# A cross-attention and mixture-of-experts kernel whose block of engine programs ends without GpSimd's drain

### Which function is being tuned?

```python
def reference(x, ctx, ...):
    x = x + cross_attention(layernorm(x), ctx, ctx)      # 16 heads of 16, softmax over 154 keys
    x = x + moe(layernorm(x))
    return x

def moe(x):                                              # x: 2048 tokens x 256
    probs = softmax(x @ router_w.T)
    vals, idx = top_k(probs, 2)
    for e in range(8):
        w = sum(where(idx == e, vals, 0), axis=-1)
        out = out + w[:, None] * (gelu(x @ w1[e].T, approximate=False) @ w2[e].T)
    return out
```

### What does the change do?

The block is opened with `no_gpsimd_drain=True`. Where all engines leave the block, GpSimd no longer executes the instruction that drains its DMA queue; the engines still meet there by semaphores. The waits inside the programs are the same, among them the last one of GpSimd's program.

```diff
         dve_passed, pool_passed = sem("dve_passed"), sem("pool_passed")
 
-        block = ctx.enter_context(nc.Block())
+        block = ctx.enter_context(nc.Block(no_gpsimd_drain=True))
```

### What does the profiler show before the change?

How to read it: one execution, slowest core, us unless ns; L and a number is a source line. 1 busy time by engine, 2 the same in 40 slices (tenths; PEclk the granted TensorE clock), 3 DMA queues, 4 the chain that set the end, 5 groups by cost and what they waited for, 6 DMA issues and landing times.

```text
span 448.7 us, 8743 instructions
## 1 busy us (share of the span) xinstructions
PE 398.8 (89%) x2766; PEld 331.8 (74%) x2767; DVE 275.3 (61%) x644; ACT 237.9 (53%) x442; POOL 203.4 (45%) x185
## 2 busy tenths in 40 slices
PE   5888798999999998667899999999999999999950
PEld 2656566768668665526799999999999889999940
DVE  2786948465486757985966656644468865744320
ACT  1697647456455664433657456444557745644410
POOL 4857567371623323123235354555443664542230
PEclk9896998999999999959999999999999999999995
DMA  7405552434610110674545534543227733232221
GB/s 243 133 1 124 123 124 74 97 87 84 169 29 27 54 49 28 231 213 152 219 122 138 140 56 118 156 61 49 44 46 226 227 49 50 35 59 24 25 30 12
DMA packets 25303, 44.09 MB, mean 98 GB/s; under 512 B 6416, under 2 KB 19856, under 8 KB 22608
## 3 DMA queue, kind: packets, MB, share of 16 engines
q0 software_dynamic: 8320, 14.99, 18.8%
q1 hardware_dynamic: 13440, 25.79, 18.3%
q10 hardware_dynamic: 3504, 2.83, 2.0%
HBM read 30.73 MB, written 12.86 MB: 97 GB/s over the span
## 4 chain that ended last, share of the span: by engine, by line
PE 65%; DMA 8%; DVE 8%; ACT 6%; issue 5%; POOL 1%; SPq 0%; ACTq 0%; POOLq 0%; DVEq 0%
PE ps_s L1878 20%; PE ps_t L1895 14%; PE ps_t L1898 7%; DMA result<-big,rowtok 4%; DMA big<-rows,gtok 3%; PE ps_s L1518 2%; PE ps_t L1568 2%; PE ps_a L1593 2%; PE ps_a L1591 2%; PE ps_c L1860 2%; PE ps_c L1593 2%; PE ps_c L1478 2%; PE ps_t L1565 2%; PE ps_c L1591 2%; DMA KB<-qd 1%
## 5 line engine op out<-in xcount | busy, mean ns | idle before, releaser
L1878 PE MATMUL ps_s<-xgT,KB 128*128 128x256 f32 x912 | 110.8, 280 | 3.0 <-DVE xgT L1389 3.0
L623 POOL DMA_INDIRECT result<-big,rowtok x38 | 63.5, 1671 | 109.9 <-DMA result<-big,rowtok 69.0
L1878 PEld LDWEIGHTS ps_s<-xgT,KB 128*128 128x128 f32 x912 | 108.6, 188 | 4.2 <-DVE xgT L1389 1.7
L1031 DVE TENSOR_REDUCE mx<-ps_s 128x4 f32<-128x616 f32 x64 | 49.1, 797 | 31.9 <-PE ps_s L1518 31.8
L591 POOL DMA_INDIRECT big<-rows,gtok x38 | 46.9, 1233 | 31.9 <-DVE gtok L1346 12.4
L1895 PE MATMUL ps_t<-KB,HTb 128*128 x160 | 56.9, 397 | 0.0
L688 ACT ACTIVATE big<-ps_t 128x512 f32<-128x512 f32 x80 | 45.3, 592 | 21.5 <-PE ps_t L1568 19.0
L915 ACT ACTIVATE big<-ps_t,wrow 128x256 f32<-128x256 f32 x38 | 18.1, 476 | 65.8 <-PE ps_t L1898 61.1
L1895 PE MATMUL ps_t<-KB 128*128 x144 | 51.7, 401 | 0.0
L1405 DVE TENSOR_TENSOR HTb<-big,HTb 128x512 fp32r<-128x512 f32 x40 | 27.7, 693 | 31.8 <-ACT big L907 31.6
L907 ACT ACTIVATE big<-ps_s 128x512 f32<-128x512 f32 x76 | 45.4, 597 | 0.0
(11 more groups left out here) (244 smaller groups left out, 712.9 us busy)
## 6 DMA issues: line engine op xcount, KB each, us to landing
VP<-in_wexp SPq DMA_DIRECT2D x8, 1024.0 KB
big<-in_wexp SPq DMA_DIRECT2D x8, 1024.0 KB, 5.1
qd<-big SPq DMA_DIRECT2D x24, 128.0 KB, 2.3
KB<-qd POOLq DMA_DIRECT2D x6, 512.0 KB, 5.6
result<-x SPq DMA_DIRECT2D x8, 256.0 KB, 3.3
rows<-xn SPq DMA_DIRECT2D x8, 256.0 KB, 2.9
KB<-qd POOLq DMA_DIRECT2D x6, 256.0 KB, 6.2
XS<-in_x ACTq DMA_DIRECT2D x1, 1024.0 KB, 5.5
```

The lines of the kernel that those rows point to most:

```text
L623: pool.indirect_dma_start(out, bass.IndirectOffsetOnAxis(rowtok[:, u, h:h + 1], 0), ys[:, 2 * (u % 2) + h, :], None, compute_op=ALU.add).t ...
L1031: dve.tensor_reduce(mx[:, i, :, 2 * k:2 * k + 2].rearrange("p a b -> p b a"), ps_s[n % 2][:, :, 0:2 * KEYS].rearrange("p b (h k) -> p b h ...
L1878: last = mm(ps_s[j // 4][:, j // 2 % 2, (j % 2) * PAIR:(j % 2 + 1) * PAIR], w1[:, w, k, j * P:(j + 1) * P], xgT[:, u % 2, a, k, :], start= ...
```

### How fast was the old version?

| | us |
|---|---|
| median of 3 runs | 449.81 |
| all runs | 449.61, 449.81, 455.3 |
| span of the profiled execution | 448.7 |
| PE busy | 398.8 (89%) |
| POOL (GpSimd) busy | 203.4 (45%) |

### What was expected?

The prediction took the end to be set by a silent 7.7 us tail after the last scatter; removing the drain's estimated 5.6 us from 449.8 us gives 444.2 us, range 442.3 to 448.9 us.

### What happened to the run time?

Change in run time: -1.6%.

With the drain left out the kernel takes 441.99 us (median of 4 executions, 441.03 to 442.22); the kernel before took 449.71 us (median of 4). The ratio is 0.9836, with a 95% interval from 0.9805 to 0.9867: 7.4 us less (449.71 x 0.0164), 6.0 to 8.8 us by the interval.

The account below looks back on a forecast made before the run.

Parts of the forecast that it names:

- silent tail: After the last scatter, complete at about 441.0 us: about 7.7 us with no instruction of any engine, on the path, until 448.7 us.
- The ceiling: End of the kernel: removing the whole tail would give 442.1 us, a gain of 1.7%, under 2% whatever the split.
- The scatters and the work ahead of them: Before 441 us: nothing is touched, so matmuls and scatters should stand in the same places.
- No row splits the tail: End of the kernel: the drain's share is only an estimate, 7.7 - 0.8 - 0.8 - 0.5 = 5.6 us in the likeliest case.
- GpSimd's waking: After GpSimd's wait for the last scatter: stays after the change, 0.80 us as in the string of scatters.
- the meeting of the engines: End of the block: one exchange of semaphores between the engines stays, taken as 0.8 us like the waking.
- the end of the programs: Last part of the tail: stays after the change, a little time, taken as 0.5 us.
- The drain has no data to wait for: Behind GpSimd's own wait for the last scatter: the drain can only cost its own handling, estimated at 5.6 us.
- The rival: End of the kernel: the tail is engines' meeting and programs' end, which may wait for the queue; 450.3 us, no separate chance.

### Why the prediction came out as it did

The main cause of the gain is one instruction: GpSimd's drain at the end of the block lasted 7.466 us, on the path, behind the last scatter, and nothing else took its place when it went. From the issue of the last scatter to the end of the span the time fell from 11.8 to 4.3 us, by 7.5 us; the measured gain is 7.4 us. With a drain put back by hand behind the last wait, and the block still in its changed form, it lasted 7.466 us again and the kernel took 449.27 us, 0.9979 of the time before (0.9945 to 1.0013).

- *The end of the kernel is a silent tail behind the last scatter, all of it on the path.* Right: the DMA engines stood idle from 442 us on, and the span ended at 448.7 us.
- *The ceiling is the whole tail, 7.7 us, so the gain stays under 2%.* Right: 1.64% (1.33% to 1.95%).
- *The scatters and the work ahead of them stay as they are.* Right: the last scatters took 3.80 and 4.25 us where they had taken 3.84 and 4.14 us. The last scatter came 2.0 us earlier in the profile after, as the first gather had done, and that is variation between executions: with the same program ahead of it and a drain behind, it was issued at 438.59 us in one run and at 434.73 us in another.
- *No row splits the tail, so the drain is the tail less 0.8 us for GpSimd's waking, 0.8 us for the meeting of the engines and 0.5 us for the end of the programs: 5.6 us, and 444.2 us in all.* This step failed, twice. A row did split it: asked for by the line on which the block closes, the trace of the kernel before shows the drain with 7466 ns. The stretches that seemed to hold no instruction of any engine count only busy ones, and a drain is not counted as busy. And the rest was mis-sized, at 2.1 us. The drain began at 441.0 us, the moment from which the forecast counted its tail, so the 0.8 us of waking were not in that tail at all; in the string of scatters they stood between the end of a wait and the issue of the next scatter, and at the end none follows. In the trace after, GpSimd's last branch of the block starts at 438.9 us, its semaphores follow at 439.0 and 439.1 us, and the span ends at 439.2 us: 0.3 us for what the forecast gave 1.3 us. So the drain's share was 7.5 us and not 5.6 us, and the time came out 2.2 us below the forecast of 444.2 us: the median of 441.99 us lies 0.3 us under the range (442.3 to 448.9 us), the median before times the ratio (449.81 x 0.9836 = 442.4 us) just inside it. It is inside by the width of the range, which reached almost to the whole tail, and not by the split of the tail.
- *The drain has no data to wait for and costs only its own handling.* Right in that the data had landed. But the handling is no fixed price. A second drain right behind the first took 0.04 us. With a drain ahead of the last 76 of GpSimd's 96 transfers, the one at the end took 6.28 us; ahead of the last 55, it took 4.55 us. That is 0.083 us for each transfer issued since the last drain (0.078 us where one drain came behind all 96), and all of it comes after the last scatter had been waited for on its semaphore. What the drain does for each transfer stays open.
- *The rival: the programs' end waits for the queue itself, and the time is 450.3 us.* No such wait showed: the span ended 0.2 us after GpSimd's first semaphore of the meeting.

The Trainium skill, in "VectorE: DVE Perf Modes", section "The DRAIN you can't avoid", tells of drains from the program's preamble and postamble that take about 12 ns on all five engines. In this case the drains at the start are near that on four engines and longer on GpSimd (durations in ns; the kernel before, the line that launches it), and the drain at the end of the block was 7466 ns, so the name of the instruction alone gives no price.

```profile
L1962 SPq DRAIN  x1: 7/7/7, 0.0 to 0.0; - x1
L1962 ACTq DRAIN  x1: 8/8/8, 0.2 to 0.2; - x1
L1962 DVEq DRAIN  x1: 10/10/10, 0.2 to 0.2; - x1
...
L1962 POOLq DRAIN  x1: 169/169/169, 0.3 to 0.3; - x1
...
L1962 PEldq DRAIN  x1: 8/8/8, 0.4 to 0.4; - x1
```

### What carries over to other kernels?

Where a span ends well after the last byte has landed, ask the trace for the line that closes the block, with its queue instructions: drains, branches and semaphores have durations there though they don't count as busy. Where GpSimd has issued many transfers and every one of them has been waited for by the end, leaving its drain out took its whole length off the end here (7.4 us by the ratio, for a drain of 7.466 us). Where a drain must stay, an earlier one in GpSimd's idle time can take its share off the path: with one behind the first 20 of 96 transfers the last drain fell from 7.47 to 6.28 us, though the kernel's times (449.27 and 448.86 us) are too close to show that gain.

### What did the runs show of the hardware that was not expected?

GpSimd's drain grew with the transfers that GpSimd had issued since the last drain, by 0.078 to 0.085 us for each, even at the end of the kernel, when the last scatter has been waited for and the DMA engines stand idle: 7.466 us behind 96, 6.280 us behind 76, 4.550 us behind 55, 0.040 us behind none. The 7466 ns came out the same to the nanosecond in three executions of three kernels. The meeting of five engines by semaphores, by contrast, took about 0.2 us (439.0 to 439.2 us in the kernel after).
